# A fused attention and feed-forward kernel: exp(k) transposed by DMA instead of TensorE, the context product 14 steps behind the logits, inputs laid out in contiguous pieces

### What does this kernel compute?

```python
q = softmax(x @ Wq, axis=-1)                  # over the features
k = softmax(x @ Wk, axis=-2)                  # over the 4096 positions
v = x @ Wv
ctx = (k.T @ v) * 0.125
h = layernorm(x + (q @ ctx / 1024) @ Wo + bo)
h_prev = shift h by one position
xr = mu_r * h + (1 - mu_r) * h_prev;  xk = mu_k * h + (1 - mu_k) * h_prev
out = layernorm(h + sigmoid(xr @ W_r.T) * (square(relu(xk @ W_k.T)) @ W_v.T))
```

### What does the change do?

- The transpose of `kx` is done by a DMA from SBUF to SBUF, issued by SyncE, for each step. The transposes of TensorE, their PSUM banks and ScalarE's copies go. `kn` has 16 buffers (was 2).
- The context product of a step comes 14 steps after its logits, in the first pass throughout, ahead of the logits of its step. P is put in at step 48.
- The logits take turns on four banks. The first window goes block by block: `wk` is laid out by blocks of 128 output features, so that a block's logits need x' and one piece of `wk`.
- x, x' and all weights are laid out on the host so that each partition's data of a load is contiguous. Weight loads are issued in another order: `wavT`, `wo` and `wq` at windows 3, 4 and 5, the three of the feed-forward part after P and the last logits window's load.
- Three `al` buffers in place of two.

```diff
-P_STEP = 32
+P_STEP = 48
+LAG = 14
-    kn = [bf(f"kn{i}", 184 + i, T) for i in range(2)]
+    kn = [bf(f"kn{i}", 184 + i, T) for i in range(16)]
...
     def sync_program(e):
...
+        def k_transpose(s):
+            e.wait_ge(kex, s + 1)
+            if s >= 16:
+                e.wait_ge(gmm, 2 * (s - 15))
+            e.dma_start_transpose(out=kn[s % 16][:].rearrange("p (t d) -> p t d", t=NT),
+                                  in_=kx[s % 8][:]).then_inc(ktr[s % 8], 16)
+
+        for s in range(32):
+            k_transpose(s)
         e.dma_start(out=mur[:], in_=mur_h.rearrange("(c p) -> p c", p=128), ...
         e.dma_start(out=muk[:], ...
         e.dma_start(out=bo_b[:], ...
+        for s in range(32, NS):
+            k_transpose(s)
...
     def gpsimd_program(e):
         def load_xt(w):
-            e.dma_start(out=xt[w % 2][:].rearrange("p (c n) -> p c n", c=8),
-                        in_=xT_h.rearrange("(c p) n -> p c n", p=128)[:, :, T * w:T * (w + 1)]
-                        ).then_inc(l_xt[w % 2], 16)
+            e.dma_start(out=xt[w % 2][:], in_=xT_h[w]).then_inc(l_xt[w % 2], 16)
...
-        for i in range(8):
-            e.dma_start(out=xt[0][:, i * T:(i + 1) * T], in_=xT_h[i * 128:(i + 1) * 128, 0:T]
-                        ).then_inc(l_first[i], 16)
-            e.dma_start(out=wk[:, i * D:(i + 1) * D], in_=wk_h[i * 128:(i + 1) * 128, :]
-                        ).then_inc(l_first[i], 16)
+        load_first(0)
+        load_wk(0)
+        for i in range(1, 4):
+            load_first(i)
+        for c in range(1, 8):
+            load_wk(c)
+        load_xt(1)
         load_xn(0)
-        load_xt(1)
...
     def tensor_program(e):
-        def k_first():
-            for i in range(8):
-                e.wait_ge(l_first[i], 32)
-                for c in range(8):
-                    m = e.matmul(bank(c), wk[:, i * D + 128 * c:i * D + 128 * (c + 1)],
-                                 xt[0][:, i * T:(i + 1) * T], start=(i == 0), stop=(i == 7))
         def k_step(s):
             w, c = s // 8, s % 8
-            if c == 0:
+            if w == 0:
+                e.wait_ge(l_wk[c], 16)
+            elif c == 0:
                 e.wait_ge(l_xt[w % 2], xt_loaded(w))
-            if s < 10:
-                e.wait_ge(tev, s - 1)
-            else:
-                e.wait_ge(kex, s - 1)
+            if s >= 4:
+                e.wait_ge(kex, s - 3)
             for i in range(8):
-                m = e.matmul(bank(k_bank(s)), wk[:, i * D + 128 * c:i * D + 128 * (c + 1)],
+                if s == 0 and i % 2 == 0:
+                    e.wait_ge(l_first[i // 2], 16)
+                m = e.matmul(bank(s % 4), wk[:, c * D + 128 * i:c * D + 128 * (i + 1)],
                              xt[w % 2][:, i * T:(i + 1) * T], start=(i == 0), stop=(i == 7))
...
-        def k_transpose(s):
-            ...
-            for t in range(NT):
-                m = e.transpose(bank_bf(t_bank(s))[:, t * 128:(t + 1) * 128],
-                                kx[s % 8][:, t * 128:(t + 1) * 128], id_b[:])
-            m.then_inc(tmm, 1)
         def g_step(s):
...
-            e.wait_ge(tev, s + 1)
+            e.wait_ge(ktr[s % 8], 16 * (s // 8 + 1))
...
-        k_first()
-        k_transpose(0)
-        for s in range(8):
-            if s < 7:
-                k_transpose(s + 1)
-            g_step(s)
-        for s in range(8, NS + 2):
+        for s in range(NS + LAG):
             if s == P_STEP:
                 p_product()
+            if s >= LAG:
+                g_step(s - LAG)
             if s < NS:
                 k_step(s)
-            if 9 <= s <= NS:
-                k_transpose(s - 1)
-            if s >= 10:
-                g_step(s - 2)
...
     def scalar_program(e):
         def k_exp(s):
             if s >= 8:
-                e.wait_ge(tmm, s - 7)
+                e.wait_ge(ktr[s % 8], 16 * (s // 8))
```

More of the change, by code:

```diff
@@ L31, in dram_in @@
         return nc.dram_tensor(name, shape, F32, kind="ExternalInput").ap()
[L33 to L41, removed]
+    xT_h = dram_in("xT", [NW, 128, 8 * T])
+    x_h = dram_in("x", [NW, 128, NT * D])
+    wk_h = dram_in("wk", [128, 8 * D])
+    wq_h = dram_in("wq", [128, 8 * D])
+    wavT_h = dram_in("wavT", [128, 8 * D])
+    wo_h = dram_in("wo", [128, 8 * D])
+    wrT_h = dram_in("wrT", [128, 8 * D])
+    wkT_h = dram_in("wkT", [128, 8 * D])
+    wvT_h = dram_in("wvT", [128, 8 * D])
     bo_h = dram_in("bo", [D])
@@ L105, in build_nc @@
     hl = [tiny(f"hl{i}", 8) for i in range(2)]
-    al = [tiny(f"al{i}", 8) for i in range(2)]
+    al = [tiny(f"al{i}", 8) for i in range(3)]
     sw = [tiny(f"sw{i}", 8) for i in range(2)]
@@ L145, in build_nc @@
     l_xt = [sem("l_xt0"), sem("l_xt1")]
-    l_first = [sem(f"l_first{i}") for i in range(8)]
+    l_first = [sem(f"l_first{i}") for i in range(4)]
+    l_wk = [sem(f"l_wkc{i}") for i in range(8)]
     l_xn = [sem("l_xn0"), sem("l_xn1")]
@@ L159, in build_nc @@
     alp = sem("alp")
-    tmm = sem("tmm")
-    tev = sem("tev")
+    ktr = [sem(f"ktr{i}") for i in range(8)]
     gmm = sem("gmm")
@@ L188, in h_from @@
         return 0 if w == NW - 2 else 2
[L190 to L195, removed]
     def sync_program(e):
@@ L201, in load_x @@
                 e.dma_start(out=xw[w % 3][:, t * D:(t + 1) * D],
-                            in_=x_h[w * T + t * 128:w * T + (t + 1) * 128, :]
+                            in_=x_h[w][:, t * D:(t + 1) * D]
                             ).then_inc(l_xw[w % 3], 16)
@@ L209, in store @@
                             in_=xw[w % 3][:, t * D:(t + 1) * D]).then_inc(sto[w % 3], 16)
-        e.wait_ge(kmm, 16)
+        def k_transpose(s):
[6 more added lines that the diff above has]
+            k_transpose(s)
         e.dma_start(out=mur[:], in_=mur_h.rearrange("(c p) -> p c", p=128),
@@ L235, in load_xt, with load_wk, load_first @@
         def load_xt(w):
-            e.dma_start(out=xt[w % 2][:].rearrange("p (c n) -> p c n", c=8),
-                        in_=xT_h.rearrange("(c p) n -> p c n", p=128)[:, :, T * w:T * (w + 1)]
-                        ).then_inc(l_xt[w % 2], 16)
+            e.dma_start(out=xt[w % 2][:], in_=xT_h[w]).then_inc(l_xt[w % 2], 16)
         def load_xn(w):
-            e.dma_start(out=xn[w % 2][:].rearrange("p (t d) -> p t d", t=NT),
-                        in_=x_h.rearrange("(a p) d -> p a d", p=128)[:, NT * w:NT * (w + 1), :]
-                        ).then_inc(l_xn[w % 2], 16)
+            e.dma_start(out=xn[w % 2][:], in_=x_h[w]).then_inc(l_xn[w % 2], 16)
         def load_w(dst, src, done):
-            e.dma_start(out=dst[:].rearrange("p (k m) -> p k m", k=8),
-                        in_=src.rearrange("(k p) m -> p k m", p=128)).then_inc(done, 16)
-        for i in range(8):
-            e.dma_start(out=xt[0][:, i * T:(i + 1) * T], in_=xT_h[i * 128:(i + 1) * 128, 0:T]
-                        ).then_inc(l_first[i], 16)
-            e.dma_start(out=wk[:, i * D:(i + 1) * D], in_=wk_h[i * 128:(i + 1) * 128, :]
-                        ).then_inc(l_first[i], 16)
+            e.dma_start(out=dst[:], in_=src).then_inc(done, 16)
+        def load_wk(c):
+            e.dma_start(out=wk[:, c * D:(c + 1) * D], in_=wk_h[:, c * D:(c + 1) * D]
+                        ).then_inc(l_wk[c], 16)
+        def load_first(i):
+            e.dma_start(out=xt[0][:, 2 * i * T:2 * (i + 1) * T],
+                        in_=xT_h[0][:, 2 * i * T:2 * (i + 1) * T]).then_inc(l_first[i], 16)
+        load_first(0)
[5 more added lines that the diff above has]
+        load_xt(1)
         load_xn(0)
-        load_xt(1)
         e.memset(id_b[:], 1.0).then_inc(ini, 1)
@@ L267, in gpsimd_program @@
             load_xt(w)
-            e.wait_ge(gmm, 16 * (w - 1))
-            load_xn(w)
-            if w == 2:
+            if w == 3:
                 load_w(wavT, wavT_h, l_wav)
+            elif w == 4:
                 load_w(wo, wo_h, l_wo)
-            elif w == 4:
+            elif w == 5:
                 load_w(wq, wq_h, l_wq)
[L275 to L280, removed]
+            if w >= 3:
+                e.wait_ge(gmm, 16 * (w - 2))
+                load_xn(w - 1)
+        e.wait_ge(gmm, 16 * (NW - 2))
+        load_xn(NW - 1)
         def load_xq(w):
@@ L286, in load_xq @@
                 e.wait_ge(qmm, NT * w)
-            e.dma_start(out=xq[:].rearrange("p (c n) -> p c n", c=8),
-                        in_=xT_h.rearrange("(c p) n -> p c n", p=128)[:, :, T * w:T * (w + 1)]
-                        ).then_inc(l_xq, 16)
+            e.dma_start(out=xq[:], in_=xT_h[w]).then_inc(l_xq, 16)
         def rstd1(w):
@@ L304, in gpsimd_program @@
         load_xq(0)
+        e.wait_ge(pmm, 16)
+        load_w(wr, wrT_h, l_wr)
+        load_w(wk2, wkT_h, l_wkf)
+        load_w(wv2, wvT_h, l_wv2)
         load_xq(1)
@@ L318, in tensor_program @@
     def tensor_program(e):
-        def k_first():
-            for i in range(8):
-                e.wait_ge(l_first[i], 32)
```

(93 more changed lines are left out.)

### Where does the old version spend its time?

One profiled execution on the slowest core, in us unless ns is written; L12 is line 12 of the kernel. 1 busy time (PEld: TensorE's weight loads), 2 busy tenths in 40 slices (PEclk: granted clock), 3 DMA queues, 4 the chain that ended last, 5 costly groups with the idle time before them and its releaser, 6 DMA issues.

```text
span 947.0 us, 14293 instructions; the slowest of 8 cores (943.5 to 947.0 us)
## 1 busy us (share of the span) xinstructions
PE 900.2 (95%) x4672; PEld 437.4 (46%) x4672; DVE 596.8 (63%) x1004; ACT 406.2 (43%) x857; POOL 60.4 (6%) x94
## 2 busy tenths in 40 slices
PE   4699999999999997899999999999999999999995
PEld 1244444444444544445445445545544544544442
DVE  0366660466665366857677668677767768786754
ACT  0333433344435404545616526435444454526442
POOL 5010010010000000000100100100000000010000
PEclk9799999999999999999999999999999999999998
DMA  9969999289321621100430340150070061002022
GB/s 122 151 95 158 135 139 158 47 137 158 62 45 55 169 89 23 23 1 1 109 114 1 58 165 1 26 197 1 1 223 1 1 173 51 1 1 90 1 89 90
DMA packets 39880, 74.86 MB, mean 79 GB/s; under 512 B 3840, under 2 KB 20224, under 8 KB 39808
## 3 DMA queue, kind: packets, MB, share of 16 engines
q0 software_dynamic: 28368, 39.85, 28.4%
q1 hardware_dynamic: 11440, 34.09, 10.0%
HBM read 97.00 MB, written 16.78 MB: 120 GB/s over the span
## 4 chain that ended last, share of the span: by engine, by line
PE 86%; DVE 5%; issue 3%; DMA 2%; ACT 2%; POOL 1%; ACTq 0%; DVEq 0%; POOLq 0%
PE pd L366 12%; PE pd L443 11%; PE pd L513 11%; PE pd L483 10%; PE pd L338 10%; PE pd L547 10%; PE pd L534 10%; PE pd L415 3%; PE pd L381 3%; PE pd L499 3%; DMA wk_sb<-wk 2%; DVE xw L887 2%; PE pd L349 2%; PE pd L458 1%; DVE bs L868 1%
## 5 line engine op out<-in xcount | busy, mean ns | idle before, releaser
L366 PE MATMUL pd<-xn,kn 128*128 128x512 bf16 x512 | 123.4, 385 | 4.2 <-ACT kn L624 4.2
L547 PE MATMUL pd<-wv_sb,ka 128*128 128x512 bf16 x512 | 121.0, 379 | 0.0
L534 PE MATMUL pd<-wr_sb,xr 128*128 128x512 bf16 x512 | 120.9, 379 | 0.0
L483 PE MATMUL pd<-m_sb,qT 128*128 128x512 bf16 x512 | 112.9, 379 | 2.8 <-DVE xw L861 1.8
L443 PE MATMUL pd<-wq_sb,xq 128*128 128x512 bf16 x512 | 114.4, 379 | 1.0 <-DVE xw L861 1.0
L513 PE MATMUL pd<-xk,wk_sb 128*128 128x512 bf16 x512 | 112.8, 379 | 1.8 <-DVE xk L900 1.8
L338 PE MATMUL pd<-xt,wk_sb 128*128 128x512 bf16 x448 | 105.7, 379 | 0.0
L723 ACT ACTIVATE th<-pd 128x512 f32<-128x512 f32 x64 | 38.4, 601 | 130.8 <-PE pd L534 130.4
L806 DVE SCALAR_TENSOR_TENSOR g_acc<-g_acc,al,pd 128x512 f32<-128x512 f32 x112 | 83.5, 747 | 14.7 <-PE pd L366 1.7
L789 DVE TENSOR_REDUCE nmt<-pd 128x1 f32<-128x512 f32 x56 | 38.7, 692 | 80.4 <-PE pd L338 80.4
L624 ACT ACTIVATE kn<-pd 128x512 bf16<-128x512 bf16 x64 | 38.1, 598 | 112.6 <-PE pd L349 112.6
(11 more groups left out here) (82 smaller groups left out, 1035.0 us busy)
## 6 DMA issues: line engine op xcount, KB each, us to landing
xw<-x SPq DMA_DIRECT2D x32, 512.0 KB, 7.0
out<-xw SPq DMA_DIRECT2D x32, 512.0 KB, 3.1
xn<-x POOLq DMA_DIRECT2D x8, 1024.0 KB, 11.5
xq<-xT POOLq DMA_DIRECT2D x8, 1024.0 KB, 9.9
xt<-xT POOLq DMA_DIRECT2D x7, 1024.0 KB, 22.0
wk_sb<-wk POOLq DMA_DIRECT2D x8, 256.0 KB, 14.6
wavT_sb<-wavT POOLq DMA_DIRECT2D x1, 2048.0 KB, 24.5
wo_sb<-wo POOLq DMA_DIRECT2D x1, 2048.0 KB, 37.0
```

Source lines behind the costliest of these rows:

```text
L366: m = e.matmul(bank(4 + 2 * (s % 2) + h), kn[s % 2][:, t * 128:(t + 1) * 128], xn[w % 2][:, t * D + 512 * h:t * D + 512 * (h + 1)], start= ...
L483: m = e.matmul(bank(2 + h), qT[:, d * T + 128 * t:d * T + 128 * (t + 1)], m_sb[:, d * D + 512 * h:d * D + 512 * (h + 1)], start=(d == 0), ...
L534: m = e.matmul(bank(4 + j % 2), xr[w % 2][:, k * T + 128 * t:k * T + 128 * (t + 1)], wr[:, k * D + 512 * h:k * D + 512 * (h + 1)], start=( ...
L547: m = e.matmul(bank(6 + j % 2), ka[:, k * T + 128 * t:k * T + 128 * (t + 1)], wv2[:, k * D + 512 * h:k * D + 512 * (h + 1)], start=(k == 0 ...
```

### How long did it take before?

| | us |
|---|---|
| runs | 947.2, 947.39, 1066.38 |
| median | 947.39 |
| profiled execution, its own time | 948.62 |
| its span (slowest core) | 947.0 |
| spans of the 8 cores | 943.5 to 947.0 |
| TensorE busy | 900.2 (95%) |
| VectorE busy | 596.8 (63%) |
| ScalarE busy | 406.2 (43%) |
| granted TensorE clock, mean | 0.989 to 0.991 |

### What was expected?

TensorE was taken to bound the first pass: 41 us start, 173 of steps, 27.6 for P and 24.2 of context give 266 against 293.4, so 947.4 - 27 = 920, plus 2 for waits and scalings: 922 us, range 910 to 950.

### Did it help?

Slower: a run takes 9.7% more time than it did.

The kernel got slower: 1037.6 us median (1033.88 to 1046.98, 4 runs) against 947.4 us, a ratio of 1.0968 with a 95% interval of 1.0875 to 1.1061. The profiled execution took 1033.88 us; the spans of its cores spread from 984.5 to 1032.3 us, where before they lay within 3.5 us of each other. The chance of "slower by over 2%" had been put at 0.18. Two runs in this document (1066.38 us of the kernel before, 992.49 us in the first experiment) are disturbed, and the ratios leave such runs out.

A forecast was written before the change was run, and what follows sets the result against it.

The forecast's parts named there:

- slower by over 2%: Whole kernel: the outcome of a time over 2% above the kernel before's 947.4 us, chance 0.18.
- TensorE sets the end of the first pass: First pass, settled stretch: TensorE is the limit wherever its operands are there; a step falls from 3.68 to 3.46 us.
- The start: Start of first pass: x' of the second window there at about 30 us, steps 8 to 13 end near 41 us.
- the same sum: First pass with TensorE's transposes kept: 41 + 50 x 3.68 + 24.2 + 27.6 gives an end near 277 us.
- 50 steps, P (the product Wv Wo) and 14 context steps give 266 us: First pass from 41 us: steps 173, P 27.6, context 24.2 us; end at 266 us against 293.4.
- The lag of 14 steps hides delay, but not a rate: First pass: the lag can't hide slow DMA transposes; eight kx buffers let ScalarE run only eight steps ahead.
- The strongest way to the other side: First pass: 64 transposes at 4.6 us (294) after a 14 us start end it near 310 us; 964 us in all.
- The small loads of `mur`, `muk` and the bias: DMA queue: mur's 4 KB load took 17.7 us to land before; a small load stands ahead of half the transposes.

The follow-up runs named there:

- the first experiment: Kernel after the change with x, x' and six weights laid out as before (wk stays in blocks), DMA transposes kept: 961.0 us median, 1.013 times the kernel before.

### Why was the prediction wrong?

The main cause of the measured outcome: the change put DMA transposes, in packets of 256 B, beside load packets that it had made 8 and 16 KB large (median 625 and 1226 ns; 98 and 173 ns before). Where both queues had much to do they took turns, one packet each, and a transpose is 512 packets. At times in the slow kernel one took up to 41.5 us by itself, and up to 83.6 us with those ahead of it, instead of 2.4; the eight `kx` buffers filled, and TensorE stood for 92 us. With nothing changed but the cut of the first pass's loads and the weights into packets of 2 KB the kernel took 959.74 us instead of 1037.6; with the large packets kept and the transposes back on TensorE it took 939.93; the kernel before took 947.4.

- "TensorE sets the end of the first pass; a step falls from 3.68 to 3.46 us." Right for the stretches without a wait: 3.45 us measured. With TensorE's transposes kept the step stayed 3.67 us (first context matmuls of two steps at 47.11 and 50.78).
- "The start: the first 14 logit steps end near 41 us." Too early by 6 us: x' of the second window was there at 36.6 us and not at 30, and six steps of 1.73 us follow it. With TensorE's transposes kept, the first context step began at 47.1 us too (40.3 before, but with six fewer blocks of logits done), there without a wait for x', in steps of 2.2 us with their transposes. That pass ended at 284.4 us, where the same sum had given 277. The start and the lag are worth 9 us of the pass without the DMA transposes (293.4 - 284.4).
- "50 steps, P (the product Wv Wo) and 14 context steps give 266 us, and so 922 us." This is the step that failed. The sum had no term for late transposes at all; measured were 92 us of waits for them, and the clock was at its lower level when TensorE came back from them. At 143.7, 178.4 and 358.7 us eight matmuls took 3.57 us where they take 1.89 elsewhere; in the stretch from 160 to 175 us, in which TensorE did nothing, the granted clock was 0.50, which is 1.2 of 2.4 GHz. The pass ended at 378.8 us: 266, 6 for the start, 92 of waits and an estimated 13 us at the lower clock, from how much longer the matmuls behind each wait took, make 377.
- "The lag of 14 steps hides delay, but not a rate, and the eight `kx` buffers let ScalarE run only eight steps ahead." Right, and this was the warning: ScalarE waited 124.4 us for transposes to land, once 33.6 us.
- "The strongest way to the other side: each transpose takes 4.6 us among the loads, 964 us." The place was right; for the kernel as changed, the size was not. The 4.6 us was a guess at a rate, worked out from no row. With load packets of 2 KB and less that is nearly the picture: one transpose in 6.1 us while loads ran, and 959.74 us. With 8 and 16 KB they came 19 to 35 us apart for a hundred microseconds. The page of before showed the packets of the loads (20,224 of 39,880 under 2 KB), and the diff made them contiguous; the sum gave the layout no term, and the layout made the difference between 961 us (as before) and 1037.6 us.
- The small loads of `mur`, `muk` and the bias ahead of half the transposes, named as a danger, did no harm: they were issued from 206.7 us on, and TensorE waited for no transpose between 184.2 and 342 us.
- The large packets made the loads little quicker: with TensorE's transposes the DMA share of the casting loads fell only from 28.4% to 25.5%, for the same 39.85 MB.

Not settled: turns one for one are not the whole of it. Of the 92 us, 11.6 (up to 55 us) and 24.4 (from 343 us) follow on stretches where the counts are one for one; 55.6 us fall between 110 and 178 us, where they are not. From 97 to 158 us 15 load packets of 8 KB lasted 14.6 to 20.9 us each instead of 0.625. Load packets of over 6 us stand in the first pass on all eight cores of the slow kernel (up to 22.9 us), and on all eight where the layout of the weights alone, or of x and x' alone, was put back. With all loads of the pass in packets of 2 KB or less, or without DMA transposes, no load packet lasted over 3.5 us. So these long packets too come only with both. One of them ran from 137.0 to 157.9 us, and behind it the engines were busy and moved next to nothing (columns: stretch, length, busy times by engine, granted clock, DMA share, GB/s):

```profile
155.00:160.00 5.00, 0.00 (x0) 0.00 (x0) 0.00 (x0) 0.00 (x0) 0.00 (x0) 0.50 1.93 44
160.00:165.00 5.00, 0.00 (x0) 0.00 (x0) 0.00 (x0) 0.00 (x0) 0.00 (x0) 0.50 1.42 19
165.00:170.00 5.00, 0.00 (x0) 0.00 (x0) 0.00 (x0) 0.00 (x0) 0.00 (x0) 0.50 1.42 16
170.00:175.00 5.00, 0.00 (x0) 0.00 (x0) 0.00 (x0) 0.00 (x0) 0.00 (x0) 0.50 1.14 17
```

In the packet records from 158 to 177 us the load packets follow one another singly, as if on one engine alone: 8 KB every 0.63 us, and from 162 to 172 us 16 KB every 1.23 us. Transpose packets, 18 ns at the median over the whole pass, last about once or twice as long as the load packet beside them, and from 162.2 to 172.1 us there are 142 of them to 9 load packets, about 16 to one. That fits 16 engines which must finish a transpose together, so that all wait for the one that is behind with its loads. The records don't name the engine, and no run took this apart, nor what held the long packets. It would also explain why the cores of one chip spread by 48 us.

What keeps 2 KB packets at 960 us and not at the 922 of the sum can mostly be told: the first pass ended at 301 us there, 35 us over 266. The first context step began at 48.2 us, 7 late; TensorE waited 18.4 us behind the exp, since a transpose came in 6.1 us and not in 3.46; and the clock was below its full level after these waits, an estimated 7 us (granted 0.91 to 0.97 in five stretches of 20 to 50 us).

### What carries over to other kernels?

Before work is moved from an engine to DMA, look at what else is in the DMA queues at that time and in what packets. Here small packets beside large ones got one turn for each large one, so that the time of a transpose was about its packets per engine times the duration of a large packet: 32 x 1.3 = 42 us by the estimate and 41.5 us measured for the one issued at 316.9 us, beside loads of 16 KB, and 6.1 us beside 2 KB. The average DMA share of before, 28.4% and 10.0% in its two large queues, looked harmless. Large contiguous packets did no harm alone (939.93 us) and cost 78 us (1037.6 against 959.74) beside a transfer in 256 B packets on which the loop waits. Cut the loads into packets of 2 KB, or keep 0.22 us of TensorE time per step, which here beat the DMA by 20 us (939.93 against 959.74). Count also how many steps the smallest ring of buffers allows, here the eight `kx` and not the lag of 14.

### What did the runs show of the hardware that was not expected?

- A DMA transpose of 128 x 512 bf16 from SBUF to SBUF went as 512 packets of 256 B and landed in 2.4 us at best. SyncE takes 1.2 us to issue one, and seven in 10 us (92 GB/s) is near what it can issue. With transposes waiting in the queue and no load packets, 1887 of their packets started in the two us from 54.0 us, which is 241 GB/s; plain loads and stores reached about 400 GB/s over two us in the same trace. The Trainium skill says in "Advanced Engine Details and Errata", section "X-Bar Transpose (TRN2)", that "TRN2 transpose DMAs are as fast as regular DMAs"; at 241 against 400 GB/s they were slower here, and the measurement decides.
- Two queues with many packets alternated packet by packet, without regard to bytes: 1.62 MB of loads against 0.03 MB of transposes in the 10 us from 340 us.
- The time of a load packet grew nearly with its size: 98 ns for 1 KB, 173 for 2 KB, 625 for 8 KB, 1226 for 16 KB. Beyond 2 KB larger packets brought the loads little.
- Load packets of 8 and 16 KB lasted up to 22.9 us, but only in kernels that also ran DMA transposes; with these transposes gone the longest took 3.1 us.
